# Graph network on one core: a partition holds four consecutive nodes instead of nodes 128 apart

### What is the reference?

```python
# layer 0
node_feat = _mlp(x, W_node, ...); edge_feat = _mlp(edge_attr, W_edge, ...)      # relu(h @ W + b), normalised over the rows
message = _mlp(concatenate([x[row], x[col], edge_feat], axis=1), W_msg, ...)
x1 = _layernorm(x + segment_sum(message, col) + node_feat, axis=-1)
# layer 1: src and dst with self loops added, deg counted over dst
def gcn_conv(x, src, dst, W, b):
    dinv = where(deg > 0, rsqrt(deg), 0)
    norm = dinv[src] * dinv[dst]
    xw = x @ W
    return segment_sum(xw[src] * norm[:, None], dst) + b
h = prelu(gcn_conv(x1, src, dst, W1, b1), a)
h = prelu(gcn_conv(h, src, dst, W2, b2), a)
out = _layernorm(x1 + h, axis=-1)
```

### What was edited?

Partition `p` of a half now holds nodes `4p` to `4p + 3` of it, where it held node `p` of each of the four tiles. So a partition's four rows of 384 bytes lie next to each other in HBM, in all five transfers that move `x1`, `z` and the output. The sums still have their nodes in plain order along the columns. To go from one order to the other, the matmuls that turn columns into rows read every fourth column as their stationary operand, and the self term writes every fourth column of PSUM; it is issued for all four tiles ahead of the edge matmuls, with one start flag for the bank. The small table `sq` is turned with strided reads and copies, once. Windows, gathers and their store are as before.

```diff
@@ -70,7 +70,7 @@
     lo_tab = nc.dram_tensor("lo", [his * P, 1], I32, kind="Internal").ap()
-    sq_tab = nc.dram_tensor("sq", [chunks, P], F32, kind="Internal").ap()
+    sq_tab = nc.dram_tensor("sq", [2 * groups, COLS], F32, kind="Internal").ap()
...
@@ -946,10 +946,10 @@
             pool.wait_ge(x_set, HALF * (h + 1))
-            pool.dma_start(x1_tab[h * COLS:(h + 1) * COLS, :].rearrange("(t p) c -> p t c", p=P), x_rows[:, h % OS]).then_inc(x_out[h % OS], 16)
+            pool.dma_start(x1_tab[h * COLS:(h + 1) * COLS, :].rearrange("(p t) c -> p t c", p=P), x_rows[:, h % OS]).then_inc(x_out[h % OS], 16)
             pool.wait_ge(z_low, 2 * (h + 1))
             pool.wait_ge(z_high, 2 * (h + 1))
-            pool.dma_start(z_tab[h * COLS:(h + 1) * COLS, :].rearrange("(t p) c -> p t c", p=P),
+            pool.dma_start(z_tab[h * COLS:(h + 1) * COLS, :].rearrange("(p t) c -> p t c", p=P),
                            z_res[:, h * HALF:(h + 1) * HALF, :]).then_inc(z_out, 16)
...
@@ -1077,7 +1077,7 @@
             for u in range(HALF):
-                last = T.matmul(of_tile(h, u), y[:, h % 2, u * P:(u + 1) * P], comb[:], start=True, stop=True)
+                last = T.matmul(of_tile(h, u), y[:, h % 2, u::HALF], comb[:], start=True, stop=True)
             last.then_inc(rows_set, 1)
...
@@ -1171,8 +1171,7 @@
     big_ps = bank[4][:, 0:DST]
-    blocks = [(b, min(P, chunks - b * P)) for b in range(-(-chunks // P))]
-    sq_cols = sb("sq_cols", [P, len(blocks), P]) if layer == 1 else None
+    sq_cols = sb("sq_cols", [halves, COLS]) if layer == 1 else None
     block = ctx.enter_context(nc.Block())
...
@@ -1193,9 +1192,8 @@
         if layer == 1:
-            for b, tiles in blocks:
-                sp.wait_ge(sq_set, b + 1)
-                sp.dma_start(sq_tab[b * P:b * P + tiles, :], sq_cols[0:tiles, b, :]).then_inc(sq_out, 16)
+            sp.wait_ge(sq_set, HALF)
+            sp.dma_start(sq_tab, sq_cols[:]).then_inc(sq_out, 16)
...
@@ -1219,7 +1217,7 @@
                     sp.wait_ge(y_set, h - XS + 1)
-                sp.dma_start(x_rows[:, x], x1_tab[h * COLS:(h + 1) * COLS, :].rearrange("(t p) c -> p t c", p=P)).then_inc(x_in[x], 16)
+                sp.dma_start(x_rows[:, x], x1_tab[h * COLS:(h + 1) * COLS, :].rearrange("(p t) c -> p t c", p=P)).then_inc(x_in[x], 16)
...
@@ -1238,9 +1236,9 @@
             V.tensor_tensor(dinv[:], dinv[:], dinv[:], ALU.mult).then_inc(consts, 1)
-            for b, tiles in blocks:
-                dve.wait_ge(sq_ps, b + 1)
-                V.tensor_copy(sq_cols[0:tiles, b, :], bank[4 + b % 2][0:tiles, 0:P]).then_inc(sq_set, 1)
+            for u in range(HALF):
+                dve.wait_ge(sq_ps, u + 1)
+                V.tensor_copy(sq_cols[:, u::HALF], bank[4 + u % 2][0:halves, 0:P]).then_inc(sq_set, 1)
         else:
...
@@ -1327,11 +1325,11 @@
         if layer == 1:
-            for b, tiles in blocks:
-                if b >= 2:
-                    pe.wait_ge(sq_set, b - 1)
-                T.transpose(bank[4 + b % 2][0:tiles, 0:P], sqs[:, b * P:b * P + tiles], ident[:]).then_inc(sq_ps, 1)
-            pe.wait_ge(sq_set, len(blocks))
+            for u in range(HALF):
+                if u >= 2:
+                    pe.wait_ge(sq_set, u - 1)
+                T.transpose(bank[4 + u % 2][0:halves, 0:P], sqs[:, u::HALF], ident[:]).then_inc(sq_ps, 1)
+            pe.wait_ge(sq_set, HALF)
         with pe.If(flag == 1):
...
@@ -1345,10 +1343,11 @@
             for u in range(HALF):
+                T.matmul(ps_s[s][0:C, u::HALF], z_res[:, h * HALF + u, :], ident[:], start=(u == 0), stop=False)
+            for u in range(HALF):
                 to = ps_s[s][0:C, u * P:(u + 1) * P]
-                T.matmul(to, z_res[:, h * HALF + u, :], ident[:], start=True, stop=False)
                 T.matmul(to, win[0:C + 1, h % WS, u, 0, 0:C], hot[0:C + 1, s, u * XW, :], start=False, stop=False)
-                last = T.matmul(to, win[0:XP, h % WS, u, 1, 0:C], hot[0:XP, s, u * XW + 1, :], start=False, stop=True)
+                last = T.matmul(to, win[0:XP, h % WS, u, 1, 0:C], hot[0:XP, s, u * XW + 1, :], start=False, stop=(u == HALF - 1))
             last.then_inc(summed, 1)
...
@@ -1357,7 +1356,7 @@
             for u in range(HALF):
-                last = T.matmul(ps_z[s][:, u * C:(u + 1) * C], part[:, s, 1, u * P:(u + 1) * P], w2[:], start=True, stop=True)
+                last = T.matmul(ps_z[s][:, u * C:(u + 1) * C], part[:, s, 1, u::HALF], w2[:], start=True, stop=True)
             last.then_inc(z_ps, 1)
...
@@ -1367,8 +1366,8 @@
                 to = ps_z[s][:, u * C:(u + 1) * C]
-                T.matmul(to, part[:, s, 0, u * P:(u + 1) * P], ident[0:C, 0:C], start=True, stop=False)
-                last = T.matmul(to, part[:, s, 1, u * P:(u + 1) * P], minus[:], start=False, stop=True)
+                T.matmul(to, part[:, s, 0, u::HALF], ident[0:C, 0:C], start=True, stop=False)
+                last = T.matmul(to, part[:, s, 1, u::HALF], minus[:], start=False, stop=True)
             last.then_inc(rows_set, 1)
...
@@ -1390,12 +1389,12 @@
         if layer == 1:
-            act.wait_ge(sq_out, 16 * len(blocks))
+            act.wait_ge(sq_out, 16)
             act.wait_ge(consts, 1)
...
-            act.dma_start(hot[C:C + 1, h % 2, 0::XW, :], sq_tab[h * HALF:(h + 1) * HALF, :].unsqueeze(0)).then_inc(sq_in[h % 2], 16)
+            act.dma_start(hot[C:C + 1, h % 2, 0::XW, :], sq_tab[h:h + 1, :].rearrange("o (u p) -> o u p", u=HALF)).then_inc(sq_in[h % 2], 16)
...
@@ -1403,7 +1402,7 @@
             act.wait_ge(z_set, HALF * (h + 1))
-            act.dma_start(z_to[h * COLS:(h + 1) * COLS, :].rearrange("(t p) c -> p t c", p=P), z_res[:, h * HALF:(h + 1) * HALF, :]).then_inc(z_out, 16)
+            act.dma_start(z_to[h * COLS:(h + 1) * COLS, :].rearrange("(p t) c -> p t c", p=P), z_res[:, h * HALF:(h + 1) * HALF, :]).then_inc(z_out, 16)
...
@@ -1425,7 +1424,7 @@
             act.wait_ge(o_set, HALF * (h + 1))
-            act.dma_start(out[h * COLS:(h + 1) * COLS, :].rearrange("(t p) c -> p t c", p=P), o_rows[:, h % OS]).then_inc(o_out[h % OS], 16)
+            act.dma_start(out[h * COLS:(h + 1) * COLS, :].rearrange("(p t) c -> p t c", p=P), o_rows[:, h % OS]).then_inc(o_out[h % OS], 16)
...
```

### Where does the old version spend its time?

How to read it: one execution, slowest core, us unless ns; L and a number is a source line. 1 busy time by engine, 2 the same in 40 slices (tenths; PEclk the granted TensorE clock), 3 DMA queues, 4 the chain that set the end, 5 groups by cost and what they waited for, 6 DMA issues and landing times. The chain is left out here.

```text
span 2362.2 us, 52716 instructions
## 1 busy us (share of the span) xinstructions
PE 2010.7 (85%) x14240; PEld 1769.1 (75%) x14240; DVE 1591.4 (67%) x6424; ACT 907.2 (38%) x2552; POOL 1367.1 (58%) x1485
## 2 busy tenths in 40 slices
PE   8799999999996599999973887888881988989887
PEld 4578887777785477777762887888881988888887
DVE  8745566566667799999982665656661666666666
ACT  6423233332332266666650221212120545545545
POOL 6777677776610033333337777777736777767660
PEclk9988799999998699999995888889885999999988
DMA  2356576666653377777754777777754888998885
GB/s 62 97 132 153 134 172 154 157 158 156 156 136 87 101 204 204 206 204 204 205 162 101 179 181 177 181 178 179 176 139 97 202 207 199 207 196 198 199 196 129
DMA packets 565711, 387.80 MB, mean 164 GB/s; under 512 B 363473, under 2 KB 511081, under 8 KB 565438
## 3 DMA queue, kind: packets, MB, share of 16 engines
q1 hardware_dynamic: 355340, 224.37, 36.7%
q0 software_dynamic: 53440, 101.51, 18.2%
q10 hardware_dynamic: 156658, 58.70, 10.9%
HBM read 248.79 MB, written 135.55 MB: 163 GB/s over the span
## 5 line engine op out<-in xcount | busy, mean ns | idle before, releaser
L1185 POOL DMA_INDIRECT l_g_rows<-z,ends_i x784 | 747.0, 953 | 315.1 <-issue 231.9
L1349 PE MATMUL bank<-ident,z_res 128*96 128x128 f32 x1568 | 341.3, 302 | 214.8 <-DVE l_hot L1262 214.5
L1262 DVE TENSOR_SCALAR l_hot<-iota_i,l_win 96x128 f32<-96x128 int32 x1568 | 333.5, 297 | 282.0 <-DMA l_win<-rows 280.6
L585 POOL DMA_INDIRECT msg<-in_x,ends_i x392 | 371.7, 948 | 124.7 <-issue 119.2
L1349 PEld LDWEIGHTS bank<-ident,z_res 128*96 128x96 f32 x1568 | 237.5, 183 | 227.2 <-DVE l_hot L1262 144.3
L1350 PE MATMUL bank<-l_hot,l_win 97*96 97x128 f32 x1568 | 334.8, 298 | 0.0
L1351 PE MATMUL bank<-l_hot,l_win 96*96 96x128 f32 x1568 | 334.3, 298 | 0.0
L949 POOL DMA_DIRECT2D x<-l_x_rows x98 | 73.6, 751 | 371.5 <-ACT l_x_rows L1116 371.5
L1404 ACT ACTIVATE z_res<-bank,dinv 128x96 f32<-128x96 f32 x392 | 101.3, 341 | 438.4 <-PE bank L1360 413.6
L1351 PEld LDWEIGHTS bank<-l_hot,l_win 96*96 96x96 f32 x1568 | 244.5, 184 | 0.0
L1350 PEld LDWEIGHTS bank<-l_hot,l_win 97*96 97x96 f32 x1568 | 244.5, 184 | 0.0
(11 more groups left out here) (213 smaller groups left out, 4128.0 us busy)
## 6 DMA issues: line engine op xcount, KB each, us to landing
l_win<-rows SPq DMA_DIRECT2D x1176, 73.5 KB, 1.9
rows<-l_g_rows SPq DMA_DIRECT2D x98, 384.0 KB, 5.7
x_win<-in_x SPq DMA_DIRECT2D x294, 72.0 KB
rows<-msg ACTq DMA_DIRECT2D x49, 392.0 KB
xc<-in_xT SPq DMA_DIRECT2D x98, 192.0 KB
l_xc<-in_xT SPq DMA_DIRECT2D x98, 192.0 KB, 2.8
x<-l_x_rows POOLq DMA_DIRECT2D x98, 192.0 KB, 3.0
z<-z_res POOLq DMA_DIRECT2D x98, 192.0 KB, 3.5
```

Source lines behind the costliest of these rows:

```text
L585: nc.gpsimd.indirect_dma_start(msg[:, c, 0:C], None, a["x"], bass.IndirectOffsetOnAxis(ends_i[:, 0, c:c + 1], axis=0)).then_inc(gathered[g ...
L1185: nc.gpsimd.indirect_dma_start(g_rows[:, g % GS, u, :], None, z_of, bass.IndirectOffsetOnAxis(ends_i[:, 0, c:c + 1], axis=0)).then_inc(gat ...
L1262: V.tensor_scalar(hot[0:XP, h % 2, u * XW + w, :], iota_i[0:XP, :], float((h * HALF + u) * P), win[0:XP, s, u, w, DST:DST + 1], ALU.add, A ...
L1349: T.matmul(to, z_res[:, h * HALF + u, :], ident[:], start=True, stop=False)
```

### How long did it take before?

| | |
|---|---|
| time, median of 3 runs | 2377.06 us (2358.79 to 2405.14) |
| profiled execution, its own time | 2363.99 us |
| its span | 2362.2 us |
| busy in the span: PE, PEld, DVE, ACT, POOL | 85%, 75%, 67%, 38%, 58% |
| mean DMA rate over the span | 164 GB/s |
| DMA packets, of which under 512 bytes | 565,711, of which 363,473 |
| share of the span of 16 DMA engines: queues q1, q0, q10 | 36.7%, 18.2%, 10.9% |

### What was predicted before the run?

VectorE bounds the first layer, GpSimd's gathers convolution 1, waits on transfers convolution 2. Only the last gains, at most 0.43 us x 98 = 42 us, expected 20 to 40, plus a few at stage ends: 2343 us, range 2300 to 2400.

### Did it help?

Change in run time: +6.9%.

The kernel after took 2517.94 us (median of 4 runs, 2507.14 to 2539.2) beside 2383.13 us for the kernel before: a ratio of 1.069, 95% interval 1.061 to 1.077. It is slower by about 135 us, and the likeliest case of the prediction (2343 us) lay on the other side.

The account below looks back on a forecast made before the run.

Parts of the forecast that it names:

- likeliest case of the prediction: Whole kernel: 2343 us, between 2300 and 2400, from 20 to 40 us gained in convolution 2; same 0.50, faster 0.30.
- The step that failed: TensorE's matmuls: strided stationary or PSUM access in float32 taken as free, since float32 records already step slowly.
- The rival: Convolutions 1 and 2: strided records at half pace make TensorE set both stages, about 2700 us; chance of slower 0.20.
- strongest way to the other side: 24 strided records a half in convolution 2, 16 in convolution 1, 0.12 us more each: 7.8 and 6.1 us a half.
- which stages would not gain: First layer, held by VectorE (118.8 of 120 us), and convolution 1, held by GpSimd's gathers (5.05 us a half), stay.
- The gain from larger packets: Convolution 2: 1536-byte packets at 84 ns against 105 for four small ones; 20 to 40 us, at most 42.
- windows of edge rows that land sooner: Convolution 2: shorter landings of windows, for which VectorE waits 78.9 us, should give most of the 20 to 40 us.

### Why was the prediction wrong?

**The main cause.** The time rose by 135 us (ratio 1.069) because a float32 stationary operand that reads every fourth column loads slower, 329 ns for 128 columns instead of 192, and TensorE had less slack than that costs in convolution 2: 0.61 us a half of 512 nodes (4.87 us busy of 5.48), where the slower loads need 1.9 us. With only the stationary operands made strided, in the kernel before, the time was 2549.9 us (ratio 1.065, 95% interval 1.055 to 1.075). With only the products of convolution 2 given contiguous operands again, the permutation done by ScalarE as it evicts the sums there, and all the rest of the change in place, it took 2388.54 us (ratio 0.996, 0.992 to 1.000). The first says that the strided loads are enough for the loss, the second that those of convolution 2 are all of it.

**The step that failed** was the one that took a strided stationary access in float32 as free, on the ground that float32 records step slowly anyway (a float32 matmul shows as two records). They step at 0.11 us with contiguous operands and at 0.23 us with strided ones, at the full clock. The sum then closes: TensorE was busy 4.87 us a half in convolution 2 (409.26 us over 84 halves), and its 16 records with the strided operand, at 0.12 us more, make it 6.79 us. That is more than the 5.48 us that the half took, so TensorE sets the pace; measured was TensorE busy without a gap at 6.83 us a half. From the first to the last addition of `x1`, convolution 2 took 660.7 us, where it took 522.5. These 138 us are nearly all of the 159 us by which the two traces differ. The other 21 lie ahead of convolution 2, which in a second trace of the unchanged kernel also began 17 us later than in the first. The page SBUF — State Buffer of the Trainium skill (section "Door 1: The DMA port swizzle") says that SBUF has 16-byte lines and that "each access that crosses to a new line pays a penalty". The weight loads agree with it: a stride of four float32 is 16 bytes, and the load grew by 137 ns. The same paragraph lists a stride of 4 in fp32 as still free; that was not so here, 192 against 329 ns, and the measurement decides. No other stride was run, so that the line size is the reason is not shown.

**The rival was named, and priced too high.** The prediction's strongest way to the other side was strided records at half their pace, 2700 us. It counted three things, and only the first cost time.
- The weight loads of convolution 2: real, at the 0.12 us a record that it used.
- The strided PSUM writes of the self term: free. Their records have a median of 273 ns in both kernels, and with them written plainly the kernel still took 2520.84 us (ratio 1.054, 1.043 to 1.065). PSUM — Partial Sum Buffer of the Trainium skill ("Specifications (TRN2)") says that any non-contiguous access pattern slows matmuls significantly; no such slowing shows in these float32 matmuls, and the measurement decides.
- The weight loads of convolution 1: real, 192 to 329 ns, but hidden. TensorE's busy time in 280 us rose from 231 to 269 us, and the half stayed at 5.07 us (5.06 before), the pace of GpSimd's gathers. The granted clock was also higher there, 0.93 against 0.86. In the first layer, likewise, TensorE became busy 120 of 120 us and the stage took 428 us instead of 425 between its first and last product.

**Right: which stages would not gain.** VectorE held the first layer (118.8 of 120 us before and after) and the gathers held convolution 1 (222 and 223 of them in 280 us). Larger packets did not move either.

**The gain from larger packets: not shown.** The prediction had four packets of 384 bytes at 105 ns of an engine's time and one of 1536 at 84 ns, and expected 20 to 40 us from it, through windows of edge rows that land sooner. With the transfers alone changed, the median was 2398.97 us against 2399.35 us; the ratio of 0.990 (0.983 to 0.997), about 24 us, rests on four of ten runs. The rows of q10, ScalarE's queue, give about 82 ns for a long packet there, and 63 ns in the kernel after, both estimates. But q1, SyncE's queue, took more, and the two together took 18,174 us of engine time, where two traces of the kernel before have 17,990 and 18,698. The DMA share in convolution 2 did fall, from 0.89 or 0.90 to 0.85. No trace shows windows that land sooner: a window lands in a median of 2.0 us in that run and in 1.9 and 2.0 us in the two traces of the kernel before, and VectorE waits 62.6 us for windows in a stretch of 320 us, where it waited 57.2 us in one of those. The traces without strided loads in convolution 2 go with the granted clock rather than with the packets: the half took 5.51, 5.51 and 5.60 us at 0.93, and 5.69 and 5.70 at 0.90, with DMA shares from 0.84 to 0.90. That the clock sets them was not tried. In the kernel after no gain could show in convolution 2, since its TensorE never waits there.

**The loss in the queues was an effect.** GpSimd's waits for the store of gathered rows rose from 32.5 to 147.1 us in the kernel after, and to 175.9 us with only the stationary operands strided, where no transfer was changed. With the operands of convolution 2 contiguous again and the long runs kept, they were 37.8 us. A likely way, not tested by itself, is that slower halves free the windows later, and that the store, issued by SyncE in one order with the loads of windows, is held up behind them.

### What carries over to other kernels?

A new layout that makes transfers cheaper has to put its permutation somewhere; price that place first, by the slack of the engine that gets it in each stage. Here, in float32, a stride of 16 bytes cost TensorE 71% more per load of 128 columns as a stationary operand (329 against 192 ns), and nothing as a PSUM output or as the PSUM input of an eviction that reads nothing strided from SBUF, so such an eviction is where to put it: the kernel that did so in convolution 2 took 2388.54 us against 2395.63. A high DMA share (0.89) beside a TensorE that is busy for 89% is no proof that fewer or larger packets shorten the stage; look for a change in the landing times and in the waits for them.

### What did the runs show that was not expected?

- The strided load takes 329 ns at both levels of the clock (329/329/330 ns in convolution 2, where the granted clock was 0.91 on average). A contiguous one took 333 ns in a stretch of the kernel before with a granted clock of 0.50 (1.2 GHz), and 192 ns at the full clock. So at 1.2 GHz the two look alike, and at 2.4 GHz only the contiguous one is faster.
- In convolution 1 the granted clock was 0.85 to 0.88 in the four traces with contiguous loads of its product, and 0.93 to 0.95 in the four with strided ones, where TensorE was busy 267 to 269 of 280 us in place of 229 to 236.
- GpSimd's own instruction for a transfer of 192 KB took 539 ns with 1536-byte runs and 750 ns with 384-byte runs, and SyncE's 350 ns against 388.
- VectorE's operation with one strided input from PSUM and one from SBUF took 1128 ns, 741 without the strides. The same kind of operation with a strided input from PSUM and a contiguous one from SBUF was unchanged at 686 ns. A strided SBUF input beside a contiguous PSUM input was not tried.
